# A software-pipelined linear-attention turn: operations reordered on TensorE, ScalarE and VectorE, and a later issue of the next step's weight loads

**Profiler page.** The page is one execution under the profiler, slowest core; times in us unless marked ns, Lnnn a source line. Parts: engine busy times, 40 slices in busy tenths (PEclk is TensorE's granted clock), DMA queues, the critical chain, the costliest instruction groups (busy, mean ns, idle before and its releaser), DMA issues. The chain is left out here.

```text
span 332.0 us, 8114 instructions; the slowest of 8 cores (322.6 to 332.0 us)
## 1 busy us (share of the span) xinstructions
PE 279.4 (84%) x3066; PEld 225.3 (68%) x3066; DVE 218.3 (66%) x572; ACT 166.8 (50%) x455; POOL 120.1 (36%) x301
## 2 busy tenths in 40 slices
PE   7883987378999898898989998988987994998983
PEld 6773665367868767785878688667856773886752
DVE  0569497459777969795597659677955252042683
ACT  1631668322873485359327825853493272222733
POOL 8022484182575138352705550585027300000000
PEclk9998999567999999999979999999999896589999
DMA  6256862492383138225722742383112200000000
GB/s 161 88 131 204 172 212 34 69 227 61 43 251 82 22 71 220 67 33 109 221 35 25 193 133 29 55 225 81 29 15 64 33 3 2 2 0 0 3 0 32
DMA packets 60071, 28.51 MB, mean 86 GB/s; under 512 B 40800, under 2 KB 55552, under 8 KB 60032
## 3 DMA queue, kind: packets, MB, share of 16 engines
q1 hardware_dynamic: 59440, 27.80, 35.0%
q10 hardware_dynamic: 592, 0.20, 0.3%
HBM read 25.72 MB, written 2.26 MB: 84 GB/s over the span
## 5 line engine op out<-in xcount | busy, mean ns | idle before, releaser
L970 DVE SCALAR_TENSOR_TENSOR conv<-bank,taps_w,conv 128x254 f32<-128x254 f32 (+2 forms) x192 | 77.1, 471 | 4.8 <-ACT conv L760 4.6
L465 PE MATMUL bank<-xT,w_in 128*128 128x256 f32 x256 | 65.9, 405 | 5.2 <-ACT silu_z L783 2.4
L418 POOL TENSOR_TENSOR prod<-blk,inv 64x15 f32<-64x15 f32 (+7 forms) x120 | 35.2, 293 | 67.4 <-DMA blk<-a_scratch 58.6
L465 PEld LDWEIGHTS bank<-xT,w_in 128*128 128x128 f32 x256 | 49.5, 203 | 13.1 <-DVE conv L970 2.6
L760 ACT ACTIVATE conv<-bank,taps_w 128x256 f32<-128x256 f32 x62 | 25.8, 468 | 58.7 <-PE bank L465 58.7
L420 POOL TENSOR_TENSOR inv<-inv,prod 64x15 f32<-64x15 f32 (+7 forms) x120 | 38.1, 317 | 9.4
L393 POOL TENSOR_TENSOR diag<-ident,beta 128x1024 f32<-128x1024 f32 x8 | 15.2, 1896 | 53.2 <-DVE W L980 50.9
L773 ACT ACTIVATE mixed<-conv 128x512 f32<-128x512 f32 x32 | 20.0, 625 | 26.0 <-DVE conv L970 25.9
L470 PE MATMUL bank<-w_in,xT 128*128 128x512 f32 x64 | 31.8, 620 | 0.0
L632 PE MATMUL bank<-wo,xgT 128*128 128x256 f32 x128 | 29.7, 385 | 2.3 <-ACT xgT L816 2.3
L632 PEld LDWEIGHTS bank<-wo,xgT 128*128 128x128 f32 x128 | 23.7, 190 | 6.1 <-ACT xgT L816 3.2
(11 more groups left out here) (191 smaller groups left out, 483.4 us busy)
## 6 DMA issues: line engine op xcount, KB each, us to landing
w_in<-L_attn_W_qkvz SPq DMA_DIRECT2D x16, 512.0 KB, 8.0
w_in<-L_attn_W_qkvz SPq DMA_DIRECT2D x16, 256.0 KB, 4.9
egb<-eg_scratch SPq DMA_DIRECT2D x16, 256.0 KB, 8.6
wo<-L_attn_W_out SPq DMA_DIRECT2D x8, 512.0 KB, 4.7
a_scratch<-AT SPq DMA_DIRECT2D x32, 32.0 KB, 1.7
U<-u_scratch SPq DMA_DIRECT2D x32, 32.0 KB, 2.1
w2s<-L_ffn_w SPq DMA_DIRECT2D x1, 704.0 KB, 10.6
w1s<-L_ffn_w SPq DMA_DIRECT2D x1, 640.0 KB, 8.1
```

The source lines that it names most:

```text
L418: pool.tensor_tensor(pr, col, row, ALU.mult).then_inc(inv_step, 1)
L465: last = nc.tensor.matmul(bank[j % 2][:, i * TOK:(i + 1) * TOK], w_in[f.par][:, k, tile_of(j, i), :], xT[:, k, :], start=(k == 0), stop=(k ...
L970: dve.scalar_tensor_tensor(out=z[:, seqs, s:T], in0=y[:, seqs, 0:T - s], scalar=taps_w[:, TAPS - 1 - s, ch:ch + 1], in1=z[:, seqs, s:T], o ...
```

**Old kernel.**

- time, median of 3 runs: 334.43 us (334.09 to 336.21)
- the profiled execution's own time: 333.75 us
- its span on the slowest core: 332.0 us (cores: 322.6 to 332.0)
- TensorE (PE) busy: 279.4 us, 84%
- VectorE (DVE) busy: 218.3 us, 66%
- ScalarE (ACT) busy: 166.8 us, 50%
- GpSimd (POOL) busy: 120.1 us, 36%
- one turn, 107.10 to 137.40 us: PE, DVE, ACT, POOL busy: 27.85, 25.02, 17.36, 14.51 us
- granted TensorE clock in that turn, share of full speed: 1.00
- mean granted clock over the span: 0.932

**Computes.**

```python
qkvz = hidden_states @ W_qkvz                       # 16 key heads, 32 value heads of 128
q, k, v, z = jnp.split(qkvz, ...)
q, k, v = jnp.split(_causal_conv_silu(concat([q, k, v]), conv_weight), ...)   # four taps in time
beta = sigmoid(b_gate); g = -exp(A_log) * softplus(a + dt_bias)
q = _l2norm(q) * K ** (-0.5); k = _l2norm(k)
def step(S, xs):                                    # for each position in time
    S = S * exp(g_t)
    delta = (v_t - einsum('bhk,bhkv->bhv', k_t, S)) * beta_t
    S = S + einsum('bhk,bhv->bhkv', k_t, delta)
    o_t = einsum('bhk,bhkv->bhv', q_t, S)
x = o * silu(z)
x = x * rsqrt(mean(x * x) + EPS) * (1.0 + norm_weight)
return x.reshape(b_, t_, VALUE_DIM) @ W_out
```

**Patch.** On TensorE, `project(a, 2)` goes ahead of `gram(a, 0)` from step 1 on. On ScalarE, `roots` goes ahead of `square_queries`, `set_u16` ahead of `tap0(f, 3)`, `copy_out` ahead of `gate(f, 0)`, and `gate(f, 1)` ahead of `square_out`. On VectorE, `scores(f, 1)` goes ahead of `norm_out`, and from step 2 on `scan(a)` moves from behind `key_norms(a)` to before `set_t32(b)`; in the last turns `norm_out` goes ahead of `set_l16`. On SyncE, the loads of step a wait in addition until `merge16(b)` is through.

```diff
--- before.py
+++ after.py
@@ -259,6 +259,7 @@
                 if f.it >= 2:
                     sp.wait_ge(proj_done, NPROJ * (f.it - 1))
                     sp.wait_ge(z1_proj, f.it - 1)
+                    sp.wait_ge(u_done, 3 * (f.it - 2) + 1)
                 for ready, tile, n, col in ((kq_ready, 0, KH, KD + f.it * KH * P), (kq_ready, KH, KH, f.it * KH * P),
                                             (vz_ready, 2 * KH, VH, 2 * KD + f.it * VH * P),
                                             (vz_ready, 4 * KH, VH, 2 * KD + VD + f.it * VH * P)):
@@ -707,8 +708,11 @@
                 if b is not None:
                     merge64(b)
                 if a is not None:
-                    gram(a, 0)
+                    if a.it == 0:
+                        gram(a, 0)
                     project(a, 2)
+                    if a.it > 0:
+                        gram(a, 0)
                 if b is not None:
                     solve(b)
                     read_out(b)
@@ -876,25 +880,29 @@
                 tail = f is None and b is not None
                 if f is not None and f.it == 0:
                     gate(f, 0)
+                if f is not None and f.it > 0:
+                    roots(f, c)
                 if f is not None:
                     square_queries(f)
                 if f is not None and f.it == 0:
                     tap0(a, 0)
                     silu(f, 3)
-                if f is not None or c is not None:
+                    roots(f, c)
+                if f is None and c is not None:
                     roots(f, c)
                 if tail:
                     copy_weights(0, len(wt_all))
-                if f is not None and f.it > 0:
+                if f is not None and f.it == 1:
                     tap0(f, 3)
-                if f is not None and f.it == 1:
                     gate(f, 0)
                 if b is not None:
                     set_u16(b)
                 if f is not None and f.it > 1:
-                    gate(f, 0)
+                    tap0(f, 3)
                 if c is not None and not tail:
                     copy_out(c)
+                if f is not None and f.it > 1:
+                    gate(f, 0)
                 if f is not None and f.it > 0:
                     silu(f, 3)
                 if b is not None:
@@ -920,10 +928,10 @@
                     silu(a, 1)
                 if f is not None and f.it == 0:
                     sum_weights(1)
-                if b is not None:
-                    square_out(b)
                 if f is not None and a is not None:
                     gate(f, 1)
+                if b is not None:
+                    square_out(b)
                 if a is not None:
                     if a.it == 0:
                         tap0(a, 3)
@@ -1131,12 +1139,14 @@
                 tail = f is None and b is not None
                 if c is not None:
                     variance(f, c)
+                if tail:
+                    norm_out(f, c)
                 if f is not None and f.it == 1:
                     scores(f, 1)
-                if tail:
-                    norm_out(f, c)
                 if b is not None:
                     set_l16(b)
+                if f is not None and f.it > 1:
+                    scores(f, 1)
                 if f is not None and f.it == 1:
                     mean_weights()
                 if c is not None and not tail:
@@ -1148,7 +1158,6 @@
                     scores(f, 1)
                     taps(a, 0)
                 if f is not None and f.it > 1:
-                    scores(f, 1)
                     taps(f, 3)
                 if b is not None:
                     set_x32(b)
@@ -1156,6 +1165,8 @@
                     taps(f, 3)
                 if f is not None and 1 <= f.it <= 3:
                     quantise_weights(f.it - 1)
+                if a is not None and a.it >= 2:
+                    scan(a)
                 if b is not None:
                     set_t32(b)
                     set_x64(b)
@@ -1167,8 +1178,9 @@
                     query_eps(f)
                 if a is not None:
                     taps(a, 1)
+                    if a.it < 2:
+                        scan(a)
                     key_norms(a)
-                    scan(a)
                     scores(a, 0)
                 if b is not None:
                     gate_out(b)
```

More of the change, by code:

```diff
@@ L922, in one @@
                     sum_weights(1)
+                if f is not None and a is not None:
+                    gate(f, 1)
                 if b is not None:
                     square_out(b)
-                if f is not None and a is not None:
-                    gate(f, 1)
                 if a is not None:
```

**Outcome.** Change in run time: +5.3%.

| | before | changed |
|---|---|---|
| median | 335.32 us (4 runs, 334.09 to 346.57) | 356.62 us (4 runs, 350.37 to 361.80) |
| profiled execution | 333.75 us | 355.19 us |
| span of its slowest core | 332.0 us | 353.5 us |
| spans of its cores | 322.6 to 332.0 us | 336.6 to 353.5 us |
| PE busy, slowest core | 279.4 us | 286.7 us |

The change makes the kernel slower: the ratio is 1.053, with a 95% interval of 1.034 to 1.072.

What follows compares the result with a forecast made beforehand. TensorE was taken to bound the attention turns. A net loss of 1.6 us in six turns, about 10 us, less 2 to 3 us won in turns without the wait, gave plus 7 us: 341.5 us, range 329 to 349.

Steps and rivals of the forecast that it cites:

- The 64-wide product starts 14.1 us after the 16-wide merge instead of 10.8: TensorE's path: egb lands at about 11.3 us, scan 2.29, transpose 0.4; 3.3 us lost in a turn with late loads.
- The reorderings win 1.7 us a turn: TensorE, seven attention turns: 1.20 us before the key products goes, perhaps 0.5 more from ScalarE; some 12 us in all.
- The way to the other side: egb lands about 9 us after the merge: 64-wide product starts at 11.8 us, loss 1.0 against gain 1.7, time about 329 us; faster by over 1%: 0.2.
- a net loss of 1.6 us a turn: TensorE, six turns with a late load: 3.3 us lost against 1.7 won, about 10 us in all.

**Why the direction was right and the size wrong.**

The main cause of the slowdown is the scan's new place on VectorE. It stands ahead of the transpose that the 64-wide product needs, and it needs egb, which the late issue delivers too late. TensorE, which goes through its part in fixed order, stands meanwhile: 24.1 us on the slowest core, 2.6 before. With the scan alone put back the ratio to the kernel before went from 1.053 to 0.996, with everything else of the change kept; with the late issue alone taken out it went to 1.024; with egb issued ahead of the weights it went to 1.011 (0.999 to 1.023) and TensorE's wait at that place to 3.9 us.

The prediction named this cause and said 341.5 us, at most 349; the four executions took 350.4 to 361.8 us, 356.6 in the median. It forecast 7 us more, and the span of the slowest core grew by 21.5 us. Two of its steps failed. It put the lower clock behind the waits at nothing, where TensorE's busy time grew by 7.3 us, and it counted some 12 us or more for the reorderings, where TensorE's other idle time shrank by 7.3. Its steps one by one:

- *The 64-wide product starts 14.1 us after the 16-wide merge instead of 10.8.* (Its terms, 11.3 + 2.29 + 0.4, add up to 14.0.) Near in four of six turns on the slowest core: 14.1, 13.2, 13.5 and 13.2 us. In the other two it was 17.1 and 17.7 us. In the turn with 17.7 us egb took 10.7 us from issue to landing in the median of its two halves, where it took 8.1 and 6.1 in two others. The prediction put one median landing time into every turn; the wait hangs on each landing, and the slowest of eight cores sets the time (the wait sums to 15.6 us on the best core, 26.0 on the worst). This term was mis-sized, though less than the others: 3.3 us a turn was counted, and it was 5.8 us in the first of the six turns, where the wait for the weights also grew from 2.3 to 3.8 us, and 3.5 us on average in the others.
- *Nothing is said of the clock.* This term was missing. Behind the wait the granted clock fell from 1.00 towards 0.5 (the lower of the two levels, 1.2 instead of 2.4 GHz): its mean in the six microseconds from the start of the 64-wide product was 0.50 to 0.72 in five of six turns on the slowest core. The stretch from that product to the end of the next 16-wide merge took 19.7 us on average over the six turns and 17.8 where the clock stayed up: 1.9 us a turn, and 1.7 to 3.2 us in a turn with a fall. That it is the idle time that brings the clock down was shown by putting idle work there: with 20 products of the identity, which covered the whole wait, the clock was 1.00 in every turn and the stretch 17.8 us each time on the slowest core; with 8 of them it fell, on the slowest core, only in the two turns where 2.1 and 3.3 us of wait remained. The changed kernel has one turn in which a wait of 2.33 us was not followed by a fall and one in which 2.32 us was, so no bound follows. The Trainium skill, "TensorE: Matmul & The Clock Gate", section "HAM oscillation — how this bites in real kernels", tells of a kernel whose waits for a DMA cost it the clock of the work behind each of them. The trace here agrees, with 1.97 us for the 64-wide product behind the longest waits (4.16 and 6.83 us) and 1.14 us behind the one of 2.33 us.
- *The reorderings win 1.7 us a turn.* Half right. They win it where it was looked for: the stretch from the 64-wide product to the end of the 16-wide merge fell from 19.5 to 17.8 us at full clock, and the 1.20 us before the key products is gone. Over the whole changed kernel the waits of TensorE for ScalarE that they aim at fell by 12.6 us (10.8 to 1.8, 2.4 to 0.8 and 2.3 to 0.3). But something is given back. Ahead of the 32-wide product 1.4 us more was waited (8.2 to 9.6), and in the first turns 2.8 us more, for weights, convolution and a small transfer; whether the change causes these last is not shown. With the scan put back the waits before the 32-wide product and the output projection, 0.48 and 0.34 us, became 0.61 before the output's transposes and 0.71 before the 32-wide product. That leaves 1.1 us (a turn of 29.15 us at full clock against 30.3). And in that kernel the clock fell within the output projection in the first four of the six turns on the slowest core: 5.3 to 5.4 us where it had been 3.72, and a turn of 30.8 us in three of them. With the late loads taken out as well it fell there in all six turns on the slowest core. So a win of some 12 us came to 0.4% in one comparison and 0.7% in the other. Why the clock falls just there is open: on two cores of the latter kernel the same waits of 0.61 and 0.71 us stand at the same place, the projection takes 3.72 us and the turn 29.16 us.
- *The way to the other side: egb lands about 9 us after the merge.* This didn't happen. Reordering the loads came nearest; with egb issued ahead of the weights TensorE hardly waited for the scan any more, and yet no gain over the kernel before is shown (ratio 1.011, 0.999 to 1.023), with the weights now late (one wait of 7.9 us).

The growth of the slowest core's span by 21.5 us splits into three. The wait ahead of the 64-wide product grew by 21.5 us (2.6 to 24.1). TensorE's busy time grew by 7.3 us (279.4 to 286.7); as it runs the same matmuls, this is put down to the lower clock. What is left over, its other idle time, shrank by 7.3 us. The prediction had the first at 20 (six times 3.3), the second at nothing and the third at 12 to 13. By turns: it forecast a net loss of 1.6 us a turn, and it was 3.0 us in five turns and 7.9 us up to the first late product, of which 2.1 us were lost before that turn's 16-wide merge. So it had the cause and the direction right, and the wait near in size when summed over the kernel, though single waits ranged from 2.3 to 6.8 us; the clock was missing from it, and the reorderings' win was counted too high.

Not settled: why egb takes so much longer in some turns and on some cores. The Trainium skill, "DMA: Bandwidth & Descriptors", section "Issuing engines are not separate DMA queues", has it that DMAs started by ScalarE, SyncE or GpSimd run on the same 16 engines and interleave. What was measured fits it: issuing egb ahead of 1.5 MB of weights brought its median landing from 7.6 to 5.8 us and made the weights late. What sets the spread from turn to turn was not tried.

**What to carry to other kernels.**

Before an operation is moved forward in an engine's fixed order, look for what it needs and when that lands, not only for how long it takes: this scan takes 2.3 us anywhere, and cost TensorE 24 us where its data was not there. A delayed load and an operation moved forward that reads it have to be priced together, with the slowest landing over turns and cores and not the median, since one core and a few turns set the time. And an idle time on TensorE is to be priced with the work behind it: here 1.7 to 3.2 us of slower matmuls behind five of the six waits, on top of the wait.

**What was not expected of the hardware.**

The clock also fell without any long wait. With only the orders of TensorE, ScalarE and VectorE changed, and neither the scan moved nor the loads delayed, TensorE of the slowest core was 96% busy (29.50 us of 30.82 in one turn) and had two waits of 0.61 and 0.71 us, and the granted clock was 0.94 over the turn in all six turns. The kernel before, with more idle time (27.83 of 30.28 us busy, waits of 1.20, 0.48 and twice 0.34 us), kept 1.00 in four of six. So a denser TensorE ended with a turn of 30.8 us against 30.3, as the output projection took 5.41 us instead of 3.72.

The same execution shows that these waits alone don't decide it. On cores 1 and 6, with 0.61 and 0.71 us at the same places, the projection took 3.72 us in all six turns, the granted clock was 1.00 in the four turns looked at and each took 29.16 us, 95% of it busy. These two cores were done in 317 us and the slowest in 329.7. On the five others the projection was slow in two to five of the six turns, always consecutive ones. With the loads delayed as well the cores differed in the same way, slow in four turns on the slowest core and in none on another. The slowest core sets the time, so a core whose clock keeps falling hides the win of 1.1 us a turn. The Trainium skill, "TensorE: Matmul & The Clock Gate", section "A second HAM failure mode: psum-queue depth-cycling", tells of short idle times between groups of matmuls that make the clock swing. The falls here come behind such short waits too, but the runs don't say what decides whether they come.
